# The causal attention core rebuilt on tiles of 128, 128 and 17 tokens with a ring of six banks, in a two-layer fusion kernel

**Profile.** The page is one execution under the profiler, slowest core; times in us unless marked ns, Lnnn a source line. Parts: engine busy times, 40 slices in busy tenths (PEclk is TensorE's granted clock), DMA queues, the critical chain, the costliest instruction groups (busy, mean ns, idle before and its releaser), DMA issues. The chain is left out here.

```text
span 5351.9 us, 95492 instructions
## 1 busy us (share of the span) xinstructions
PE 4154.1 (78%) x26543; PEld 2646.2 (49%) x26543; DVE 3616.3 (68%) x8340; ACT 2328.8 (44%) x4738; POOL 566.3 (11%) x905
## 2 busy tenths in 40 slices
PE   6999788700058888677778777688869999799998
PEld 5777566600035555355555555466624444355554
DVE  4555333388868888776767677477767777477777
ACT  1222233376533333266777777533336666311110
POOL 0111000000000000100000000022211111122221
PEclk9999899955579999767777787799979999899999
DMA  2222233378944444333222222277745444311110
GB/s 82 74 74 74 73 144 134 149 243 284 391 169 127 127 127 128 92 74 74 74 67 70 76 70 65 64 186 193 191 100 126 121 118 123 89 51 52 54 53 30
DMA packets 397633, 617.00 MB, mean 115 GB/s; under 512 B 49690, under 2 KB 316541, under 8 KB 397533
## 3 DMA queue, kind: packets, MB, share of 16 engines
q1 hardware_dynamic: 388284, 614.39, 39.8%
q0 software_dynamic: 9248, 1.39, 0.2%
HBM read 345.06 MB, written 269.21 MB: 115 GB/s over the span
## 5 line engine op out<-in xcount | busy, mean ns | idle before, releaser
L1222 PE MATMUL ps<-k_downT,f_o 128*91 128x256 f32 x1152 | 259.8, 385 | 459.5 <-DVE f_o L1130 459.4
L2812 PE MATMUL ps<-m_we,m_xT 128*128 128x512 f32 x1104 | 505.0, 601 | 0.0
L2143 DVE TENSOR_REDUCE e_neg<-ps 128x2 f32<-128x546 f32 x512 | 369.7, 723 | 131.7 <-PE ps L1916 122.7
L1222 PEld LDWEIGHTS ps<-k_downT,f_o 128*91 128x91 f32 x1152 | 182.8, 161 | 528.2 <-issue 461.7
L2078 ACT ACTIVATE e_probT<-ps 128x546 f32<-128x546 f32 x512 | 320.6, 627 | 229.5 <-PE ps L1922 224.9
L1493 PE MATMUL ps<-c_mask_kq,c_identb 91*91 91x91 bf16 x1536 | 322.4, 241 | 107.1 <-ACT g_probT L1607 75.0
L1495 PE MATMUL ps<-g_q,g_k 102*91 102x273 bf16 (+5 forms) x1536 | 327.1, 293 | 49.7 <-DVEq L1680 48.4
L2747 DVE SCALAR_TENSOR_TENSOR m_acc<-ps,m_weight,m_acc 128x256 f32<-128x256 f32 x552 | 257.6, 480 | 115.6 <-PE ps L2812 102.2
L2812 PEld LDWEIGHTS ps<-m_we,m_xT 128*128 128x128 f32 x1104 | 202.7, 192 | 212.5 <-issue 195.5
L587 DVE TENSOR_REDUCE b_new<-b_gu 128x1 f32<-128x1638 f32 x64 | 119.0, 1859 | 275.8 <-ACT b_gu L651 275.8
L1493 PEld LDWEIGHTS ps<-c_mask_kq,c_identb 91*91 91x91 bf16 x1536 | 215.1, 150 | 177.0 <-ACT g_probT L1607 129.5
(11 more groups left out here) (324 smaller groups left out, 9613.6 us busy)
## 6 DMA issues: line engine op xcount, KB each, us to landing
s_gate<-b_gu SPq DMA_DIRECT2D x32, 819.0 KB, 4.6
s_up<-b_gu SPq DMA_DIRECT2D x32, 819.0 KB, 6.0
c_g<-s_gate SPq DMA_DIRECT2D x32, 819.0 KB, 7.1
s_gated<-c_g SPq DMA_DIRECT2D x32, 819.0 KB, 8.6
d_g<-s_gated SPq DMA_DIRECT2D x32, 819.0 KB, 10.9
d_u<-s_up SPq DMA_DIRECT2D x32, 819.0 KB, 11.0
s_o<-d_o SPq DMA_DIRECT2D x32, 819.0 KB
f_o<-s_o SPq DMA_DIRECT2D x32, 819.0 KB, 4.8
```

Source lines behind the costliest of these rows:

```text
L1222: last = nc.tensor.matmul(ps[0:R, t // 2, (t % 2) * D:(t % 2 + 1) * D], o[:, u, k, t * R:(t + 1) * R], downT[:, k, :], start=(k == 0), sto ...
L2143: nc.vector.tensor_reduce(neg[:, u, g // 2, :, 4 * (g % 2) + a], ps[:, bank:bank + 2, 0:T], AX.X, ALU.max, negate=True).then_inc(S["looked ...
L2812: last = nc.tensor.matmul(ps[0:R, EBANK[m % 4], :], xT[:, u, k, t * R:(t + 1) * R], we[:, k, 2 * p:2 * p + 2, :].rearrange("p e d -> p (e ...
```

**Timings so far.**

| | us |
| --- | --- |
| median of 3 runs | 5362.57 |
| lowest to highest | 5350.57 to 5363.12 |
| the profiled execution, its own time | 5353.59 |
| its span | 5351.9 |

**Computes.**

```python
h = concat([patches(x) @ W.T, txt], axis=1)              # [32, 273, 256]
h = h + _L0_attn_ref(_layernorm(h), ...)                 # causal attention
h = h + _L0_ffn_ref(_layernorm(h), ...)                  # quantised feed-forward
h = h + _L1_attn_ref(_layernorm(h), ...)                 # causal, 16 heads of 16, three kinds
h = h + _L1_ffn_ref(_layernorm(h), ...)                  # attention again (not causal), then experts

# in _L0_ffn_ref; every act_qdq needs the largest |x| of the whole tensor
x = act_qdq(x)                                           # clip(round(x / scale)) * scale
up, gate = act_qdq(x @ w_up.T), act_qdq(x @ w_gate.T)    # lpbq_dequant of the weights left out

# in _L1_attn_ref, heads 0 to 5, 6 to 9, 10 to 15
sdpa:  softmax(q k^T * 0.25 + causal) v
hyp:   tq = sqrt(1/curv + sum(q*q)); tk likewise
       inner = q k^T - tq tk^T
       dis = sqrt(1/curv) * arccosh(max(-curv * inner, 1 + 1e-7))
       softmax(1 / (1e-6 + dis) + causal) v
cos:   q, k normalised;  softmax(q k^T * 4 + causal) v
```

**Change tried.**

1. `attention_causal` replaces `attention_core`. Tiles are 128, 128 and 17 tokens, so by key a head has 273 + 145 = 418 columns in one bank. The masks of a head's two big tiles are one matmul. The 17-token rests of four heads share one matmul group, stacked in bands of 32 partitions. All units of scores and looks share a ring of six banks in one written-out order. For the hyp heads, passes run over all four heads at once (`ALL` = 4 * 420 + 18 = 1698 columns); the logarithm with a scale of its own for each head remains one instruction a head. The twelve products (three tiles of four heads) of a group are issued in one go. The scale of 4 of the cos heads goes into q and k ahead of it, so heads are reordered.
2. `q` and `k` are padded to 288 columns a head, and `v` is stored as [T, H * VW] by phase f1 and loaded in five pieces.
3. Phase b quantises a batch between the gate half and the up half of the batch before it, into a tile `xq` of its own.
4. The last core loads q and k before its constants are set, uses 99 rows of depth in place of 128, and leaves out three memsets.

```diff
# phase b
+            def quantise(n, u, i):
+                act.wait_ge(x_loaded[u], 16 * (i + 1))
+                act.wait_ge(S["xq"].sem, S["xq"].before(n))
+                nc.scalar.activation(xm[:, u], x[:, u], ACT.Identity, scale=inv, bias=magic).then_inc(S["xm"].sem, 1)
...
+            pipeline(act, NB, ((copy(0), 0), (quantise, 1), (copy(1), 0)))
...
+            pipeline(dve, NB, ((largest(0, "g", amax_gate), 0), (scale_x, 1), (largest(1, "u", amax_up), 0)))
...
# causal core
+        UNITS = [(MAIN, 0), (PRE, 0), (PRE, 1), (MAIN, 1), (PRE, 2), (PRE, 3), (MAIN, 2), (PRE, 4), (PRE, 5),
+                 (MAIN, 3), (PRE, 6), (PRE, 7), (PRE, 8),
+                 (MAIN, 4), (PRE, 9), (MAIN, 5), (PRE, 10), (MAIN, 6), (PRE, 11), (MAIN, 7),
+                 (MAIN, 8), (PRE, 12), (MAIN, 9), (PRE, 13), (MAIN, 10), (PRE, 14), (MAIN, 11), (PRE, 15), (PRE, 16),
+                 (MAIN, 12), (MAIN, 13), (MAIN, 14), (MAIN, 15)]
...
+        def bank_of(b, unit):
+            return (len(UNITS) * (b % 2) + AT[unit]) % RING
...
+            def look(bank, of_q, of_k):
+                mask_two(bank, mask_look, 256)
+                over(bank, 0, 128, of_q[:, 0:128], of_k[:, 0:128])
+                return over(bank, 128, 256, of_q[:, 128:256], of_k[:, 0:256])
...
+            def by_key(bank, of_k, of_q, masked_):
+                over(bank, 0, T, of_k[:, 0:128], of_q[:, 0:T], masked_)
+                return over(bank, T, T - 128, of_k[:, 128:256], of_q[:, 128:T], masked_)
...
+                for a in range(4):
+                    start = col if t == 2 else a * W + col
+                    last = nc.tensor.matmul(ps[32 * a:32 * a + VW, SUM, q0:T],
+                                            vrest[:, u, g, a, :] if t == 2 else vp[:, u, t, 4 * g + a, :],
+                                            probT[:, s % 2, start:start + T - q0],
+                                            start=(t == 0), stop=(t == NT - 1), tile_position=(0, 32 * a))
...
+                nc.scalar.activation(probT[:, s % 2, a * W:a * W + w], ps[:, bank_of(b, (MAIN, x)), 0:w], ACT.Exp)\
+                    .then_inc(S["exp"].sem, 1)
...
+                nc.scalar.activation(hu[:], hu[:], ACT.Ln).then_inc(S["hl"].sem, 1)
...
+                nc.vector.tensor_reduce(neg[:, u, :, h], thirds(b, y), AX.X, ALU.max, negate=True)\
+                    .then_inc(S["looked"].sem, 1)
...
+                nc.vector.scalar_tensor_tensor(out=hu[:], in0=hw[:, u], scalar=2.0, in1=hw[:, u],
+                                               op0=ALU.add, op1=ALU.mult).then_inc(S["hu"].sem, 1)
...
# last core
-            sp.wait_ge(ones_set, 1)
-            sp.wait_ge(cleared, 5)
             for u in range(2):
                 for half in range(2):
                     load_qk(u, u, half)
+            sp.wait_ge(cleared, 2)
...
-                    last = nc.tensor.matmul(ps[:, bank + t, 0:T], k[:, u, h, t * 128:(t + 1) * 128],
-                                            q[:, u, h, :], start=True, stop=True)
+                    last = nc.tensor.matmul(ps[:, bank + t, 0:T], k[0:DEEPER, u, h, t * 128:(t + 1) * 128],
+                                            q[0:DEEPER, u, h, :], start=True, stop=True)
```

More of the change, by code:

```diff
@@ L674, in _, with both @@
             S["mm"].give(pe)
[L675 to L689, removed]
+            def both(n, u, i):
+                pe.wait_ge(S["xq"].sem, S["xq"].at(n))
+                for m in range(2 * FT):
+                    if m < 4:
+                        pe.wait_ge(S["out"].sem, S["out"].before(n))
+                    else:
+                        pe.wait_ge(S["out"].sem, S["out"].at(n, m - 3))
+                    w = (gateT, upT)[m // FT]
+                    for k in range(CT):
+                        last = nc.tensor.matmul(ps[:, 4 * u + m % 4, 0:T],
+                                                w[:, k, (m % FT) * 128:(m % FT + 1) * 128],
+                                                xq[:, u, k, :], start=(k == 0), stop=(k == CT - 1))
+                    last.then_inc(S["mm"].sem, 1)
+            pipeline(pe, NB, ((both, 0),))
 def phase_c(nc, NB, magic, gate_dram, scale, inv, g2_dram, amax_g2):
@@ L1286, in sb @@
         def sb(n_, shape, dt=F32):
-            return ctx.enter_context(nc.sbuf_tensor(f"{name}_{n_}", shape, dt))
+            return ctx.enter_context(nc.sbuf_tensor(f"g_{n_}", shape, dt))
         def sem(n_):
[L1290 to L1308, removed]
@@ new lines, in attention_causal @@
+        AT = {unit: p for p, unit in enumerate(UNITS)}
+        S_LOOK = (9, 10, 11, 12, 14, 15)
+        S_REST = (13, 16)
+        q = sb("q", [DEEPER, 2, PLAIN, PAD], BF16)
+        k = sb("k", [DEEPER, 2, PLAIN, PAD], BF16)
+        qh = sb("qh", [DEEPH, 2, NHYP, PAD], BF16)
+        kh = sb("kh", [DEEPH, 2, NHYP, PAD], BF16)
+        qs = sb("qs", [PARTS, 2, NHYP, T], BF16)
+        ones = sb("ones", [PARTS, 128], BF16)
+        mask_look = sb("mask_look", [128, 2, 128], BF16)
+        mask_main = sb("mask_main", [128, 2, 128], BF16)
@@ new lines, in store, with batch @@
+            def store(n, u):
+                sp.dma_start(ctx_dram[n, 0:WHOLE].rearrange("(t p) d -> p t d", p=128),
+                             out[:, u, 0:2].rearrange("p t h w -> p t (h w)")).then_inc(stored[u], 16)
+                sp.dma_start(ctx_dram[n, WHOLE:T], out[0:REST, u, 2].rearrange("p h w -> p (h w)"))\
+                    .then_inc(stored[u], 16)
+            def batch(i, u, previous, second, third):
+                n, at = 2 * i + u, (i, u)
+                if previous and second:
+                    sp.wait_ge(S["pv"].sem, S["pv"].at((i, u - 1)))
+                    sp.sem_inc(passed, 1)
+                    load_v(n + 1, 1 - u)
+                if second:
+                    sp.wait_ge(S["s"].sem, S["s"].at(at, 4))
+                    sp.sem_inc(passed, 1)
+                    load_y(n + 2, u)
+                if third:
+                    sp.wait_ge(S["look"].sem, S["look"].at((i, u + 1), 9))
+                    sp.sem_inc(passed, 1)
+                    load_z(n + 3, 1 - u)
+                if previous:
+                    sp.wait_ge(S["out"].sem, S["out"].at((i, u - 1)))
+                    sp.sem_inc(passed, 1)
+                    store(n - 1, 1 - u)
+                if second:
+                    sp.wait_ge(S["s"].sem, S["s"].at(at, 12))
+                    sp.sem_inc(passed, 1)
+                    load_x(n + 2, u)
@@ L1441, in _ @@
+            sp.wait_ge(cleared, CLEARED)
             for u in range(2):
[L1442 to L1443 removed]
+                load_z(u, u)
+                load_x(u, u)
+                load_y(u, u)
                 load_v(u, u)
[L1445 to L1447 removed]
+            sp.wait_ge(S["look"].sem, S["look"].at((0, 0), 9))
+            sp.sem_inc(passed, 1)
+            load_z(2, 0)
@@ L1448, in _ @@
+            batch(NB // 2 - 1, 1, True, False, False)
+            sp.wait_ge(S["out"].sem, S["out"].at((NB // 2 - 1, 1)))
+            store(NB - 1, 1)
             for u in range(2):
-                batch(NB // 2 - 1, u, False)
-            for u in range(2):
-                sp.wait_ge(stored[u], 16 * (NB // 2))
+                sp.wait_ge(stored[u], 32 * (NB // 2))
         @block.gpsimd
         def _(pool):
-            nc.gpsimd.memset(k[96:full], 1.0).then_inc(ones_set, 1)
-            pool.wait_ge(ones_set, 1)
@@ new lines, in lay, with body @@
+            def lay(n, u, p):
+                pool.wait_ge(S["lo"].sem, S["lo"].at(n, p + 1))
+                pool.sem_inc(passed, 1)
+                for part in range(PARTS):
+                    to = qs[part:part + 1, u, :, :] if p else q[DEEP + part:DEEP + part + 1, u, 0:NS, 0:T]
+                    pool.dma_start(to, shift[0:NHYP if p else NS, u, p, part, :]).then_inc(laid[u][p], 16)
+            def body(i, b, here, earlier, posts):
+                _, (now, u, _), (then, tu, _) = sides(i, b)
+                if here[MAIN]:
+                    spread_hyp(now, u)
+                    lay(now, u, 1)
+                if here[PRE]:
+                    spread_plain(then, tu)
+                    lay(then, tu, 0)
@@ new lines, in mask_rest, with over @@
+            def mask_rest(bank, mask, col):
+                nc.tensor.matmul(ps[:, bank, col:col + REST], c["identb"][:], mask[:], start=True, stop=False,
+                                 skip_group_check=True)
+            def over(bank, col, w, stationary, moving, masked_=True, rows=slice(0, 128), **tile):
+                return nc.tensor.matmul(ps[rows, bank, col:col + w], stationary, moving, start=not masked_, stop=True,
+                                        skip_group_check=masked_, **tile)
@@ new lines, in look, with look_rest @@
+            def look(bank, of_q, of_k):
+                mask_two(bank, mask_look, 256)
+                over(bank, 0, 128, of_q[:, 0:128], of_k[:, 0:128])
+                return over(bank, 128, 256, of_q[:, 128:256], of_k[:, 0:256])
```

(228 more changed lines are left out.)

813 lines of the change are left out of this document (397 added, 416 removed).

**After the run.** Faster: a run takes 3.2% less time than it did.

| | before | after |
| --- | --- | --- |
| median, us | 5359.44 (4 runs) | 5188.17 (4 runs) |
| lowest to highest, us | 5350.57 to 5363.12 | 5177.8 to 5192.48 |
| span of the profiled execution, us | 5351.9 | 5190.8 |

The ratio is 0.968, with a 95% interval of 0.966 to 0.970: 3.2% faster, 171 us. The forecast was 4975 us in a range of 4870 to 5090; the kernel is faster, but gained less than half of the 387 us that were expected.

The account below looks back on a forecast made before the run. The prediction took short instructions and hand-overs, not any engine, to bound the causal core. Gains of 320 (core) + 57 (phase b) + 15 (last core) - 5 (set-up) = 387 us gave about 4975 us, range 4870 to 5090.

Parts of the forecast that it names:

- What bounds the core before: Causal core before: about 35.7 us a batch, PE 28, ACT 26, DVE 25; short instructions and hand-overs are the limit.
- What the work costs: Causal core, estimated work a batch: ACT 20 to 21 us, DVE 21 to 22, PE 21 to 22 at clock near 0.77.
- The period: Causal core: three engines near 21 us and one ring give some 25.7 us a batch, so 320 us go over 32.
- one late unit stops the whole ring: Causal core's fixed order: a late unit could stop all; at 38 us every batch the core would lose about 75 us.
- The granted clock: TensorE in the causal core: 17 us a batch at full clock, 21 to 22 if it stays near 0.77.
- Rows of 546 bytes: Causal core's q and k loads: with late units, the strongest way to a slower kernel, some 5370 to 5440 us.
- Quantising ahead: Phase b: PE waits 70.3 us in all for the quantised x; quantising ahead removes some 57.
- The last core's start: Last core: its earlier loads save about 15 us.
- The causal core's set-up: Ahead of the causal core: longer set-up costs 5 us.

**Why the gain was under half of the forecast.**

**The main cause.** The rebuilt causal core needs, for its four hyp heads, a shift that is known only after their distances. It travels through a relay: GpSimd and TensorE turn the largest scores into rows, ScalarE and VectorE by turns split them into three bf16 parts, and three small DMAs lay the parts in place. TensorE reaches the first head's scores that need the shift 7.0 us too early in every batch, 224.3 us in all. The core gained 49 us instead of the 320 that were forecast. With that one wait taken out, the scores reading rows of zeros in place of the shift, the kernel took 4940.8 us instead of 5188.2. With the relay's second and third part only made earlier, the same instructions in another order, it took 4970.6 us.

That 4970.6 us lies beside the forecast of 4975 is in part luck. The core gained 272 us in that run (1141.6 to 869.7 us), 48 less than forecast, and the rest of the program gained 114 where 67 were forecast.

**What bounds the core before: argued, not shown.** The prediction said that no engine was the limit before, at 28, 26 and 25 us of work in 35.7 us a batch, but short instructions and hand-overs. The rows bear out the first half. No run took the hand-overs of the kernel before apart. The change took 5 to 7 us of work a batch off each engine.

**What the work costs: right in direction, sized well.** Estimated were 21 to 22 us a batch for VectorE and 20 to 21 for ScalarE; measured 19.5 and 18.8. One pass over 1698 columns was put at 1.9 us and takes 1918 ns; an exponential of 418 columns at 0.51, and takes 0.518 in the plain heads and 0.552 in the hyp heads. The 11.3 us a batch that the prediction set against sixteen new ones is the busy time of all 32 exponentials before, 262.1 us of the plain heads and 98.0 us of the hyp heads over 32 batches. TensorE was put at 21 to 22 us at a clock near 0.77 and is busy 23.5 us at 0.72.

**The period: wrong, and this step failed.** From three engines near 21 us and one ring the prediction made 25.7 us a batch. Measured are 34.1. It summed the engines and added a margin; it never followed the hyp heads' shift through its relay in the new static order. Among the signs of a slower kernel it named that one late unit stops the whole ring, but it named no unit and put nothing for one into the sum. In the changed kernel's order, the second part stands on ScalarE behind four further exponentials, a copy and two passes of 1.6 us, the third on VectorE behind the pass of 1.93 us; the DMAs are issued right behind six loads; and the first scores that need them follow on TensorE with no other work in between. In the kernel before, the relay served all ten heads at once, and the masks of the scores waited 26.9 us for it in all. The 25.7 us were a fair number for a core without this wait: 26.3 us with the wait out, 27.2 with the parts early.

**The granted clock: a term that was left open.** The prediction had TensorE's work for a full clock and for 0.77. It came out at 0.72. The wait took part in that: the clock was 1.00 ahead of a wait of 7.87 us, and 0.50 for 4.3 us behind it, where the sixteen products of a group took 1.62 us against 0.88 earlier in the batch. Over the core it is 0.72 with the wait and 0.82 without. With the wait out a batch took 26.3 us instead of 34.1: TensorE was idle for 5.6 us less, as 1.4 of the 7.0 came back elsewhere, and busy for 2.3 us less (21.2 against 23.5). The wait is not all that lowers the clock: with it out, the clock was still 0.50 in the 5 us behind another wait of 2.98 us. And shortening the wait gave no clock back. With the loads moved behind the relay the wait was 3.0 us a batch, the clock 0.72 and TensorE busy 24.1 us.

**Rows of 546 bytes: named as a risk, left out of the sum.** The prediction gave them as the way in which the time could rise. They do cost: with contiguous rows of 4368 bytes for the same loads the kernel took 5146.0 us, 42 us less. The relay then landed after 3.7 us instead of 5.1, and the wait was 48.7 us shorter. With the loads moved behind the relay it landed after 1.5 us, and the kernel took 5065.9 us. The Trainium skill, DMA: Bandwidth & Descriptors, section "Issuing engines are not separate DMA queues", says that transfers started by SyncE and by GpSimd run on the same 16 engines and interleave. The trace agrees: the relay is issued by GpSimd, the loads by SyncE, and landing goes from 1.5 to 5.1 us with the DMA engines 88% busy. The Trainium skill, DMA: Bandwidth & Descriptors, section "Anatomy of one DMA — SWDGE (gpsimd) path", puts the fixed cost of a transfer at about 2.0 us; here the undisturbed ones land in 1.5 us, and that is the figure to go by for this kernel.

**Phase b: right mechanism, undersized.** Quantising ahead was to remove some 57 us of the 70.3 that TensorE waited for x. The wait fell to 17.1 us, so 53 us; the 17.1 are one wait ahead of the first batch. But the phase became 84.8 us shorter. From the first to the last copy out of a bank, before and after (busy time by stretch, TensorE first, its clock third from the end):

```profile
619.40:1057.60 438.20, 384.48 (x1532) 306.83 (x1531) 142.32 (x156) 173.71 (x414) 0.00 (x0) 0.93 0.37 140
619.90:973.30 353.40, 353.38 (x1532) 289.72 (x1530) 142.44 (x157) 167.95 (x414) 0.00 (x0) 1.00 0.46 173
```

The gaps gave 53.7 us, and the same 1532 matmuls took 31.1 us less, as the granted clock went from 0.93 to 1.00. The term was mis-sized by what the clock gave.

**The last core's start: right in direction, undersized.** Loading before the constants are set was put at 15 us; the stretch from the last batch of the phase before to the core's first exponential became 24.0 us shorter. Fewer memsets fall into the same stretch, and no run took the two apart. The core itself did not gain from 99 rows of depth in place of 128 (-4.5 us from first to last exponential); a matmul there has a median of 282 ns in both kernels. The causal core's set-up was to cost 5 us, and this term had the wrong sign: the stretch to its first exponential became 7.8 us shorter.

**Still open.** 26.3 us a batch remain with the wait out, with TensorE busy 81%. The trace shows one more wait there, 77.1 us in 25 times or about 3 us a batch, where TensorE turns the hyp maxima only after VectorE has divided the batch before, which stands behind a pass of 1.92 us. What it would give to remove it was not tried.

**What to carry to other kernels.**

When heads or tiles are regrouped into fewer, longer instructions, walk each chain that crosses engines through the new order, with its DMAs, and compare its end with the first reader; the sum of busy times bounds the period only if every such chain ends in time. A small DMA that an engine waits for should be issued before bulk loads and as soon as its data can exist: moving two 0.4 us instructions forward was worth 218 us here. A gap can be worth more than its length when it goes altogether: here 53.7 us of gaps closed in phase b made the phase 84.8 us shorter, and 224 us of waiting taken out made the core 251.5 us shorter with the shift left out and 223 us shorter with its parts early. A gap that was only shortened gave less: 127 us of waiting less were worth 122 us, and 49 were worth 42.

**What the runs showed of the hardware.**

- After 7.87 us without matmuls the granted clock was 0.50 for the next 4.3 us of dense work, then 1.00 for the next 2.8 us; sixteen products of one shape took 1.62 us at the lower clock and 0.88 us at the higher. With the relay's wait out, a wait of 2.98 us was followed by 5 us at 0.50. In phase b, closing gaps of 53.7 us in 438 brought the clock from 0.93 to 1.00, and with it 31.1 us more than the gaps.
- Three DMAs of 2.1 KB landed 1.5 us after issue with the loads moved behind them, 3.7 us behind loads in rows of 4368 bytes, and 5.1 us behind the same bytes in rows of 546.
- Time of DMA engines for one MB in the core, share times 16 engines times 900 us over the MB of the hardware queue, all its transfers together: 0.364 * 14400 / 65.95 = 79 us with the short rows, 0.286 * 14400 / 68.23 = 60 us with the long ones.
- Depth of 99 rows instead of 128 left a bf16 matmul of 273 columns at a median of 282 ns.
